# Layer 1's row phase: a row routed in the step of its projections, logits ahead of queries, each scaled copy releasing its scatter, z loaded three rows ahead

### Which function is being tuned?

```python
xn = _layernorm(x, axis=-1)                      # x: (8, 512, 128)
# attention: 16 heads
q = xn @ Wq.T + bq;  k = xn @ Wk.T + bk;  v = xn @ Wv.T + bv
# routing: two of eight experts for each token
scores = softmax(xn @ gate_w.T, axis=1)          # logits of 8 experts
top_scores, sel = lax.top_k(scores, 2)
order = argsort(sel.reshape(-1), stable=True)
routed_in = xn[order // 2] * top_scores.reshape(-1)[order][:, None]
# then SwiGLU of each expert on its tokens
x = x + attention(q, k, v) + experts(routed_in)
```

### Which lines change?

Routing moves one step earlier, into the step in which the row is projected. TensorE computes the logits before queries and keys, and `ranks` before the values. VectorE copies the logits out and chooses the experts before it inverts the deviation of row t and before it takes the queries. ScalarE makes the scaled copies of row t-2 one step after the routing, between the turned copy of row t-1 and the logarithm of row t; each copy now raises the semaphore that its own scatter waits for (before, the eighth copy raised it for all). z is loaded three rows ahead of its use.

```diff
-        share_ready, scaled_done, ... = signal("share_ready"), signal("scaled_done"), ...
+        share_ready, scaled_done, ... = signal("share_ready"), signal("scaled_done", 2 * QT), ...
 ...
         def _(sp):
+            for t in steps[0:3]:
+                load_z(t)
             for t in steps:
-                if active(t, 0, B):
-                    ... load of z, row t
+                if active(t + 3, 0, B):
+                    load_z(t + 3)
 ...
         def _(dve):
             for t in steps:
                 if active(t, 0, B):
                     ... x sum and ln_stats of row t
-                if batch:
-                    choose_two(*batch)              # row t-2
                 if active(t, 2, B):
                     ... low parts of row t-2
                 if active(t, 1, B):
                     u = t - 1
+                    dve.wait_ge(logits_ps.sem, logits_ps.done(u))
+                    dve.tensor_copy(k.logits[:, here(u), :], ps[:, LOGIT, ...]).then_inc(logits_done.sem, 1)
+                    choose_two(*batch_of(u))
+                if active(t, 0, B):
+                    invert(t)
+                if active(t, 1, B):
+                    shares(*batch_of(u))
+                    rows(*batch_of(u))
                     ... queries of row u
-                if active(t, 0, B):
-                    invert(t)
-                if batch:
-                    shares(*batch)
-                if active(t, 1, B):
                     ... values of row u
-                    dve.wait_ge(logits_ps.sem, logits_ps.done(u))
-                    dve.tensor_copy(k.logits[:, here(u), :], ps[:, LOGIT, ...]).then_inc(logits_done.sem, 1)
-                if batch:
-                    rows(*batch)
             tables()
 ...
         def _(pool):
             def scatter_row(u):
                 pool.wait_ge(rows_ready.sem, rows_ready.done(n))
-                pool.wait_ge(scaled_done.sem, scaled_done.done(n))
                 for m in range(2 * QT):
+                    pool.wait_ge(scaled_done.sem, scaled_done.after(u, m))
 ...
         def _(act):
             for t in steps:
+                ... normalised row t-1 (was behind the float16 copy)
                 ... float16 copy of row t-2
+                ... turned copy of row t-1 (was behind the logarithm of row t)
+                if active(t, 2, B):
+                    u = t - 2
+                    act.wait_ge(share_ready.sem, share_ready.done(u))
+                    for c in range(2):
+                        for tile in range(QT):
+                            act.activation(scaled[:, c, u.n * QT + tile, :], ...).then_inc(scaled_done.sem, 1)
                 ... logarithm and exponential of row t
                 if active(t, 1, B):
+                    act.wait_ge(minus_best.sem, minus_best.done(u))
+                    act.activation(lowered[:, :, :], lowered[:, :, :], ACT.Exp).then_inc(probs_exp.sem, 1)
                     ... keys of row u
-                ... scaled copies of row t-2, one semaphore step behind the eighth
 ...
         def _(pe):
                     ... turns of row u, wait for the turned copy
+                    ... logits of row u (were last)
                     ... queries and keys of row u
+                    ranks(*batch_of(u))
                     ... values of row u
-                if batch:
-                    ranks(*batch)
```

More of the change, by code:

```diff
@@ L908, in middle1 @@
         route_step, hot_done, minus_best, probs_exp = signal("route_step"), signal("hot_done"), signal("minus_best"), signal("probs_exp")
-        share_ready, scaled_done, ranked, rows_ready = signal("share_ready"), signal("scaled_done"), signal("ranked"), signal("rows_ready")
+        share_ready, scaled_done, ranked, rows_ready = signal("share_ready"), signal("scaled_done", 2 * QT), signal("ranked"), signal("rows_ready")
         counted_all, tables_ready = signal("counted_all"), signal("tables_ready")
@@ L928, in _, with load_z @@
         def _(sp):
-            for t in steps:
-                if active(t, 0, B):
[L931 to L934, removed]
+            def load_z(t):
+                if t.past(4):
+                    sp.wait_ge(summed.sem, summed.done(t - 4))
+                sp.dma_start(z_tile[:, t.phase, :, :], k.z[t.n:t.n + 1, :, :].rearrange("b (j p) d -> p (b j) d", p=P))\
+                  .then_inc(z_in[t.phase].sem, 16)
+            for t in steps[0:3]:
+                load_z(t)
+            for t in steps:
+                if active(t + 3, 0, B):
+                    load_z(t + 3)
                 if active(t, 2, B):
@@ L1060, in _ @@
             for t in steps:
-                batch = batch_of(t - 2) if active(t, 2, B) else None
                 if active(t, 0, B):
@@ L1074, in _ @@
                     u = t - 1
+                    dve.wait_ge(logits_ps.sem, logits_ps.done(u))
+                    dve.tensor_copy(k.logits[:, here(u), :], ps[:, LOGIT, 0:QT * E].rearrange("p (j e) -> p j e", j=QT))\
+                       .then_inc(logits_done.sem, 1)
+                    choose_two(*batch_of(u))
+                if active(t, 0, B):
+                    if t.past(2):
+                        dve.wait_ge(xn_done.sem, xn_done.done(t - 2))
+                    invert(t)
+                if active(t, 1, B):
+                    shares(*batch_of(u))
+                    rows(*batch_of(u))
                     dve.wait_ge(qk_proj.sem, qk_proj.done(u))
@@ L1079, in _ @@
                        .then_inc(q_ready.sem, 1)
-                if active(t, 0, B):
-                    if t.past(2):
-                        dve.wait_ge(xn_done.sem, xn_done.done(t - 2))
-                    invert(t)
-                if batch:
-                    shares(*batch)
-                if active(t, 1, B):
                     dve.wait_ge(v_proj.sem, v_proj.done(u))
@@ L1089, in _ @@
                                       wide(k.row[:, R_V1, :]), ALU.add).then_inc(v_ready.sem, 1)
-                    dve.wait_ge(logits_ps.sem, logits_ps.done(u))
-                    dve.tensor_copy(k.logits[:, here(u), :], ps[:, LOGIT, 0:QT * E].rearrange("p (j e) -> p j e", j=QT))\
-                       .then_inc(logits_done.sem, 1)
-                if batch:
-                    rows(*batch)
             tables()
@@ L1112, in _ @@
             pool.memset(zeros[:, :, :], 0.0).then_inc(zero_set.sem, 1)
[L1114 to L1120, removed]
+            for u in steps[0:B]:
                 scatter_row(u)
@@ L1128, in _ @@
             for t in steps:
-                batch = batch_of(t - 2) if active(t, 2, B) else None
+                if active(t, 1, B):
+                    u = t - 1
+                    act.wait_ge(shift_done.sem, shift_done.done(u))
+                    for j in range(QT):
+                        act.activation(k.y[:, u.n * QT + j, :], k.x_sum[:, u.n * QT + j, :], ACT.Identity,
+                                       bias=shift[:, u.par, j:j + 1], scale=rstd[:, u.par, j:j + 1]).then_inc(xn_done.sem, 1)
                 if active(t, 2, B):
@@ L1138, in _ @@
                     u = t - 1
[L1139 to L1142, removed]
+                    act.wait_ge(turned.sem, turned.done(u))
+                    if u.past(2):
+                        act.wait_ge(logits_ps.sem, logits_ps.done(u - 2))
+                        act.wait_ge(v_proj.sem, v_proj.done(u - 2))
+                    act.copy(xnT[:, u.par, :], ps[:, TURN + u.par, :]).then_inc(turned_ready.sem, 1)
+                if active(t, 2, B):
[3 more added lines that the diff above has]
+                        for tile in range(QT):
+                            act.activation(scaled[:, c, u.n * QT + tile, :], k.y[:, u.n * QT + tile, :], ACT.Identity,
+                                           scale=share[:, u.par, c, tile:tile + 1]).then_inc(scaled_done.sem, 1)
                 if active(t, 0, B):
@@ L1164, in _ @@
                                    scale=k.balance[:, 1:2]).then_inc(k_ready.sem, 1)
[L1165 to L1171, removed]
         @block.tensor
@@ L1197, in _ @@
                     if u.past(1):
+                        pe.wait_ge(logits_done.sem, logits_done.done(u - 1))
+                    for j in range(QT):
+                        mm = pe.matmul(ps[:, LOGIT, j * E:(j + 1) * E], xnT[:, u.par, j * P:(j + 1) * P], k.gateT[:, 1, :],
+                                       start=True, stop=True)
+                    mm.then_inc(logits_ps.sem, 1)
+                    if u.past(1):
                         pe.wait_ge(q_ready.sem, q_ready.done(u - 1))
```

### What did one profiled run look like?

The page is one execution under the profiler, slowest core; times in us unless marked ns, Lnnn a source line. Parts: engine busy times, 40 slices in busy tenths (PEclk is TensorE's granted clock), DMA queues, the critical chain, the costliest instruction groups (busy, mean ns, idle before and its releaser), DMA issues. The chain is left out here.

```text
span 1266.6 us, 25796 instructions
## 1 busy us (share of the span) xinstructions
PE 990.7 (78%) x8908; PEld 644.5 (51%) x8908; DVE 811.0 (64%) x1771; ACT 694.8 (55%) x1325; POOL 579.8 (46%) x833
## 2 busy tenths in 40 slices
PE   2789654989858988888864563399999599999997
PEld 1456432777654544444422342288888244554453
DVE  1566341767649999999924776033333799999992
ACT  1356443868614777777753643122222377777775
POOL 3467546111022466655650566311110467777774
PEclk9899876999986999999985665699999599999998
DMA  4321032678752222222201443466664111121110
GB/s 134 108 51 51 35 109 83 177 199 232 214 162 71 70 73 77 75 72 70 66 18 52 121 121 104 137 181 195 183 193 141 44 43 53 53 55 51 53 49 27
DMA packets 151763, 126.71 MB, mean 100 GB/s; under 512 B 23760, under 2 KB 134272, under 8 KB 151648
## 3 DMA queue, kind: packets, MB, share of 16 engines
q1 hardware_dynamic: 141904, 107.05, 29.7%
q0 software_dynamic: 8016, 17.71, 4.8%
q10 hardware_dynamic: 1728, 0.46, 0.2%
HBM read 77.83 MB, written 44.70 MB: 97 GB/s over the span
## 5 line engine op out<-in xcount | busy, mean ns | idle before, releaser
L2098 ACT ACTIVATE attend_probs<-attend_attend_ps 128x512 f32<-128x512 f32 x640 | 354.2, 600 | 156.4 <-PE attend_attend_ps L2172 145.8
L2172 PE MATMUL attend_attend_ps<-attend_q,attend_ks 50*128 50x512 f16 (+3 forms) x1024 | 236.8, 308 | 23.2 <-ACT attend_probs L2098 20.6
L2061 POOL TENSOR_SCALAR_AFFINE_SELECT attend_probs<-attend_probs 128x512 f32<-128x512 f32 x256 | 159.6, 638 | 158.6 <-ACT attend_probs L2098 157.5
L2140 PE MATMUL attend_attend_ps<-attend_ks,attend_q 48*128 48x512 f16 (+3 forms) x1024 | 191.2, 317 | 25.5 <-DMA attend_ks<-k_stack 16.3
L2185 PE MATMUL attend_attend_ps<-attend_probs,attend_vals 128*32 128x512 f32 (+3 forms) x2048 | 183.4, 455 | 0.0
L2267 DVE TENSOR_REDUCE attend_neg_max<-attend_attend_ps 128x2 f32<-128x1024 f32 x128 | 155.5, 1215 | 13.9 <-PE attend_attend_ps L2152 13.2
L2152 PE MATMUL attend_attend_ps<-identb,stairs 64*128 64x128 bf16 (+1 forms) x1280 | 144.1, 213 | 0.0
L2172 PEld LDWEIGHTS attend_attend_ps<-attend_q,attend_ks 50*128 50x128 f16 x1024 | 70.4, 94 | 122.7 <-ACT attend_probs L2098 68.4
L2269 DVE TENSOR_REDUCE attend_neg_max<-attend_attend_ps 128x2 f32<-128x768 f32 x128 | 121.5, 949 | 7.2 <-PE attend_attend_ps L2152 6.9
L2152 PEld LDWEIGHTS attend_attend_ps<-identb,stairs 64*128 64x128 bf16 x1280 | 103.6, 100 | 19.8 <-issue 4.7
L1845 PE MATMUL experts_experts_ps<-experts_rowsT,experts_w_in 128*128 128x256 f32 (+1 forms) x468 | 110.9, 387 | 1.6 <-ACT experts_rowsT L1794 1.5
(11 more groups left out here) (319 smaller groups left out, 1939.0 us busy)
## 6 DMA issues: line engine op xcount, KB each, us to landing
experts_w_in<-in_L_ffn_w_dram SPq DMA_DIRECT2D x78, 176.0 KB, 2.4
q_stack<-middle_parts SPq DMA_DIRECT2D x24, 256.0 KB, 3.4
k_stack<-middle_parts SPq DMA_DIRECT2D x24, 256.0 KB, 3.6
attend_q<-q_stack SPq DMA_DIRECT2D x64, 96.0 KB
attend_ks<-k_stack SPq DMA_DIRECT2D x64, 96.0 KB
middle_w_in<-in_L_ffn_W_dram SPq DMA_DIRECT2D x23, 256.0 KB
middle_w_out<-in_L_ffn_W_dram SPq DMA_DIRECT2D x23, 256.0 KB
experts_rows<-sorted POOLq DMA_DIRECT2D x39, 128.0 KB, 2.5
```

The lines of the kernel that those rows point to most:

```text
L2061: pool.affine_select(out=block_, in_=block_, compare_op=ALU.is_ge, fill=0.0, base=0, pattern=[[0, GH], [1, P]], channel_multiplier=-1).the ...
L2098: act.activation(probs[:, u.par, 2 * c + side, :], ps[:, PROB + side, :], ACT.Exp, scale=SCALE ** -2)\
L2140: pe.matmul(ps[:, bank + side, col:col + (qt + 1) * P], q[rows(side, KR), g, pair, qt * P:(qt + 1) * P], ks[rows(side, KR), g, pair, 0:(qt ...
L2172: mm = pe.matmul(ps[:, PROB + side, col:col + S - kt * P], ks[rows(side, KM), g, pair, kt * P:(kt + 1) * P], q[rows(side, KM), g, pair, kt ...
```

### What were the times without the change?

| what | value |
|---|---|
| median of 3 runs | 1260.5 us |
| the profiled execution | 1268.18 us, span 1266.6 us, mean granted TensorE clock 0.895 |
| busy in the whole span | PE 990.7, DVE 811.0, ACT 694.8, POOL 579.8 us |
| `middle1`, its first load to the first load of `experts1` | 671.89 to 806.95 us |
| first and last scatter start (L1109) | 700.59, 797.82 us |
| VectorE, choice of two experts, L991 to L1004 | 740.82 to 744.69 us |
| VectorE, sum and statistics of a row, L1065 to L379 | 738.84 to 740.91 us |
| VectorE, low parts of a row, L1072 | 1.21 us |
| VectorE, rest of the routing: shares L1010 to L1012, row numbers L1018 to L1020 | 0.59 and 0.67 us |
| VectorE, queries L1078, values L1088 | 0.81 and 0.68 us |
| ScalarE, float16 copy L1136, turned copy L1154, eight scaled copies L1169 | 1.03, 0.59 and 2.44 us |
| zeroing of the tails, L948 | 790.82 to 802.80 us |

### Faster or slower?

Change in run time: -1.3%.

The changed kernel took 1243.63 us (median of 4 runs, 1239.32 to 1245.35) against 1260.29 us before (4 runs, 1257.8 to 1261.35): 0.9865 of the time, 95% interval 0.9834 to 0.9897, 17 us less. The forecast was 1306 us, slower.

What follows compares the result with a forecast made beforehand. A loop between GpSimd and VectorE was taken to bound the phase: 9 + 11.8 = 20.8 us a row would end the tables 54 us later. Since some rows may get by earlier, it took 46 us: 1306 us, range 1246 to 1318.

Steps and rivals of the forecast that it cites:

- the block of the logits copy by the scatters: In `middle1`, VectorE's logits copy can't start while GpSimd scatters; waiting for all eight costs 10.1 + 1.7 us a row.
- a loop between GpSimd and VectorE: In `middle1`, scatters hold up VectorE's logits copy, and the row numbers behind it hold up the next scatters: period 12.8 us.
- The second witness for that step: In layer 0, a copy of the same kind, its matmuls done at 199.4 us, starts at 209.2 amid scatters.
- The rival: In `middle1`, the copy slips between two scatters, waits stay near 2 us or vanish: 1247 us; chance of faster 0.25.
- The end of the tables: In `middle1`, the tables end at 789.1 us before and were forecast to end at 843, 54 us later.

### Why was the prediction wrong?

The step that failed is the block of the logits copy by the scatters. The prediction took it that this copy can't start while GpSimd scatters, charged it 10.1 + 1.7 us a row, and so came to rows of 20.8 us and a kernel 46 us slower. In the changed kernel the copy waited for no scatter, the rows took 10.2 us and the kernel was 17 us faster.

What made it faster. The phase ends when GpSimd's 64 scatters are through: in seven of eight kernels the next phase's first load came 9.1 to 9.6 us after the start of the last scatter, and in the eighth (scaled copies put back in their own step) 11.2 us, where the zeroing of the tails ended later. The phase's length is therefore the start of the first scatter, the stretch from first to last, and these 9 us. In the profiles of the two kernels the change took 7.0 us from the first (28.7 to 21.7 us, a row is routed a step earlier) and 14.8 us from the second (97.2 to 82.4 us). 64 scatters back to back, one each 1.275 us, need 80.3 us from first to last.

The 14.8 us come from a loop that the change opened. Before, a row's eight scaled copies (2.4 us) stood on ScalarE ahead of the next row's float16 copy and normalised row; the turning, the projections, the queries and the shares that release the next scaled copies hung from these. That chain took 12.4 us where it was read, in the kernel before with the wait of the logits taken away, and the rows of the kernel before came every 12.8 to 13.0 us. After, the scaled copies stand behind the turned copy of the next row, the period is 10.2 us, and GpSimd, which needs 10.2 us for eight scatters, has no idle time beyond the 0.30 us ahead of each (0.46 once); VectorE has none either. With the scaled copies put back in their old place and all else changed, the period was 13.0 us, the phase 17.0 us longer and the time 1259.85 us, 0.9983 of the kernel before (0.9955 to 1.001): this is the main cause. With the scaled copies moved a step later and nothing else changed, the period fell to 11.3 to 11.7 us, but the first scatter came 5.6 us later and the time was 0.9981 of the kernel before (0.9955 to 1.0006). Both parts are needed: the order of ScalarE for the period, the routing a step earlier so that the scatters don't start later for it.

Point by point:

- That a loop between GpSimd and VectorE bounds the phase, with the logits copy waiting for the scatters, was wrong, and the root of the miss. The wait was there (14.1 us in 6 rows), and it lined up with the end of the scatters in all six. But with a multiplication by 1.0 in the copy's place the wait vanished, the period was 12.4 to 12.7 us in place of 12.8 to 13.0 and the time 1.000 of before (0.9983 to 1.0017); the idle time only moved to the queries. It was slack beside a chain that ran through ScalarE and TensorE at the same time and had nearly the same length.
- That the copy can't start while GpSimd scatters is the step that turned the sign. In the changed kernel the copy never waited for a scatter, but there it fell into the gap between two. Shifted by 0.6 us into the middle of one, it didn't wait either; the phase grew by 3.0 us, less than 0.6 us for each of eight rows. Nor did it wait in the middle of a scatter in the kernel before once the scaled copies were made a step later.
- The second witness for that step, a copy in layer 0 that stood from 199.4 to 209.2 us while GpSimd scattered, was seen in the one profile of the kernel before. The change doesn't touch layer 0, and in the other seven profiles the same copy started within 0.1 us of the end of its matmuls, with the scatters running.
- The rival, at a chance of 0.25, was that the copy slips into a gap between two scatters or its wait vanishes: a VectorE step of 10.4 us, the tables of the experts (which rows each one gets) 14 us earlier and 1247 us. The step is 10.2 us, the copy does fall into a gap, and the kernel took 1243.6 us. The sum of VectorE's work was right; that the time came so near is in part luck. The loss of the wait by itself gave no time (1.000 of before), and it was ScalarE's order that let VectorE reach its 10.2 us. The 14 us don't follow from the rival's own terms either: seven steps of 2.4 us are 16.8 us, without the step saved, and the tables came 20.0 us sooner. GpSimd's start, 7.0 us earlier, by which the phase's end moves, was in no sum.
- The end of the tables was taken for what ends the phase. The scatters end it. Here both moved alike (counted from the phase's start, the last step of the tables came 20.0 us sooner, the last scatter 21.8 us), so nothing came of it. With the scaled copies moved a step later alone, the tables came 12.3 us sooner and the phase was only 4.7 us shorter.
- Of the change's smaller parts, releasing each scatter by its own copy is worth 1.9 of the 7.0 us at the first scatter (with one release for all eight it came 23.6 us into the phase) and 1.5 us of the phase. Loading z three rows ahead was not tried alone; VectorE waited for z 2.7 us in two rows before and 2.8 us in one row after.
- The idle times of ScalarE and TensorE weren't followed around the loop; the prediction put what the scaled copies hold up at nothing. TensorE waited 27.9 us in six rows for the normalised row before; that chain led back to the scaled copies, and the change moves exactly those.

### What carries over to other kernels?

A wait that lines up with another engine's end in every row may still be slack, until the chain from one release to the next has been added up on all engines; where two chains have nearly the same length, taking one wait away gives next to nothing. A wait seen in one profile of a kernel is worth looking up in code that a change leaves alone, in the profile of another. An engine that runs its program in order delays everything behind a block: put work that only feeds a queue (here 2.4 us of scaled copies) behind the work from which the next row hangs. For an engine that does a fixed amount of work in a phase, ask when it starts, how long it idles, and what stands behind its last instruction; a reordering that speeds up the rows can delay the start by as much.

### What did the runs show of the hardware?

- A float32 copy out of PSUM by VectorE waited 1.9 to 3.3 us ahead of the logits in six rows of the kernel before, each time until 1.2 to 1.8 us after the end of the row's last scatter; a multiplication by 1.0 at the same place, in the middle of a scatter, didn't wait; and the same copy didn't wait in the middle of a scatter in the changed kernel shifted by 0.6 us (six rows), nor in the kernel before with the scaled copies a step later (six rows). So neither the form nor the scatter alone makes the wait. What does stays open; the kernel before was profiled once, and in that execution alone a copy of layer 0 waited 9.8 us as well.
- GpSimd gives way instead, to operations of VectorE with two inputs in SBUF, the on-chip memory. In the phase `middle1` of the eight profiles 52 scatters took over 1.1 us in place of 0.97, up to 1.92. Every one of them started while such an operation ran, and ended 0.83 to 0.94 us after it. The Trainium skill, in "SBUF — State Buffer", section "SBUF: two separate sides", says that VectorE and GpSimd share a pair of ports under an exclusive lock, which VectorE needs in its two-port modes or, against a GpSimd instruction that reads SBUF, with two inputs in SBUF; whichever starts first holds it for its whole instruction, and the other blocks. The 52 scatters agree with a block of GpSimd. The other way round the traces don't agree: low parts that started 0.15 us into a scatter (735.79 us in the changed kernel) took 1.19 us, as did those that started with no scatter running (694.84 us). Where the two started within 0.04 us of each other, five times in the eight profiles, the scatter took 0.96 or 0.97 us and the low parts 1.25 to 1.29. A scatter doesn't hold such a lock for the whole of its recorded time. The logits copy has one input, in PSUM, and tells nothing of the lock.
- Eight scatters of 128 rows cost GpSimd 10.2 us where none of them was lengthened, with 0.30 us ahead of each; from the last start to the next phase's first load passed 9.1 to 9.6 us in seven of eight kernels.
